# Running 23 expert pieces ahead of the last scatters in a spiking-attention and mixture-of-experts block

**Profile.** The page is one execution under the profiler, slowest core; times in us unless marked ns, Lnnn a source line. Parts: engine busy times, 40 slices in busy tenths (PEclk is TensorE's granted clock), DMA queues, the critical chain, the costliest instruction groups (busy, mean ns, idle before and its releaser), DMA issues.

```text
span 520.6 us, 9746 instructions
## 1 busy us (share of the span) xinstructions
PE 343.4 (66%) x2634; PEld 287.9 (55%) x2634; DVE 384.2 (74%) x1382; ACT 287.0 (55%) x683; POOL 212.9 (41%) x233
## 2 busy tenths in 40 slices
PE   2566766554785475533210899999999999999100
PEld 2344434332463253222100799999999999999100
DVE  5688799999789879999881466666666666665196
ACT  3457575676564736444221466666666666666073
POOL 3000000073560074636776055655556555555300
PEclk9876667677558556755555799999999999999755
DMA  6901011121111122212292222222222222221399
GB/s 168 299 16 24 8 23 17 17 57 48 44 54 17 17 58 57 57 47 57 65 283 62 71 73 74 83 76 75 70 83 68 74 76 69 77 75 37 100 350 304
DMA packets 62150, 43.37 MB, mean 83 GB/s; under 512 B 29057, under 2 KB 56745, under 8 KB 62096
## 3 DMA queue, kind: packets, MB, share of 16 engines
q1 hardware_dynamic: 53648, 28.85, 21.0%
q0 software_dynamic: 6720, 12.97, 8.0%
q10 hardware_dynamic: 1728, 0.94, 0.7%
HBM read 22.09 MB, written 19.91 MB: 81 GB/s over the span
## 4 chain that ended last, share of the span: by engine, by line
PE 50%; DVE 31%; ACT 5%; issue 4%; DMA 4%; POOL 4%; ACTq 1%; POOLq 0%; DVEq 0%; SPq 0%
PE PS L1245 19%; PE PS L1234 5%; PE PS L1235 5%; DVE U L929 5%; PE PS L1236 5%; PE PS L1088 5%; DVE VV L921 5%; DVE H_all L911 5%; POOL by_expert L443 4%; PE PS L1159 3%; PE PS L1221 2%; DVE stats L659 2%; DVE X L1052 2%; PE PS L1110 2%; ACT XN L492 2%
## 5 line engine op out<-in xcount | busy, mean ns | idle before, releaser
L443 POOL DMA_INDIRECT by_expert<-XG,place x98 | 97.9, 999 | 180.8 <-DVE place L820 152.4
L459 POOL DMA_INDIRECT by_token<-osp,target x112 | 110.2, 984 | 93.8 <-issue 79.4
L1245 PE MATMUL PS<-w_now,hid 128*128 128x128 f32 x896 | 108.8, 275 | 0.0
L1245 PEld LDWEIGHTS PS<-w_now,hid 128*128 128x128 f32 x896 | 104.7, 192 | 0.0
L593 ACT ACTIVATE hid<-PS,b1c 128x256 f32<-128x256 f32 x224 | 88.3, 476 | 21.3 <-PE PS L1236 16.8
L599 ACT ACTIVATE w_now<-W_s 128x512 f32 x56 | 35.4, 632 | 61.3 <-PE PS L1245 61.1
L1234 PE MATMUL PS<-rows_high,w_high 128*128 128x256 f32 x224 | 68.5, 306 | 0.8 <-DVE rows_low L1008 0.4
L1235 PE MATMUL PS<-rows_low,w_high 128*128 128x256 f32 x224 | 63.7, 284 | 0.0
L1236 PE MATMUL PS<-rows_high,w_low 128*128 128x256 f32 x224 | 63.6, 284 | 0.0
L1024 DVE TENSOR_TENSOR osp<-PS,b2b 128x256 f32<-128x256 f32 x56 | 23.7, 424 | 51.5 <-PE PS L1245 51.5
L1088 PE MATMUL PS<-xT,wT 128*128 128x392 f32 x96 | 61.1, 767 | 0.7 <-ACT xT L503 0.7
(11 more groups left out here) (168 smaller groups left out, 572.5 us busy)
## 6 DMA issues: line engine op xcount, KB each, us to landing
rows_in<-by_expert SPq DMA_DIRECT2D x56, 130.0 KB, 2.1
X<-in_x SPq DMA_DIRECT2D x7, 448.0 KB, 6.2
out<-X SPq DMA_DIRECT2D x7, 448.0 KB, 5.7
xT<-by_token SPq DMA_DIRECT2D x3, 896.0 KB, 7.5
H_all<-in_L_ffn_W SPq DMA_DIRECT2D x1, 2048.0 KB, 10.3
by_token<-osp,target POOLq DMA_INDIRECT x112
H_all<-by_token SPq DMA_DIRECT2D x2, 896.0 KB, 11.9
W_s<-by_token SPq DMA_DIRECT2D x2, 896.0 KB, 11.8
```

Of the source, the lines that this page charges most:

```text
L443: pool.indirect_dma_start(by_expert, bass.IndirectOffsetOnAxis(ap=place[g % SENDING][:, k, r:r + 1], axis=0), XG[g % SENDING][:, r, :], No ...
L459: pool.indirect_dma_start(by_token, bass.IndirectOffsetOnAxis(ap=target[b][:, a:a + 1], axis=0), rows_out[b][:, a, :], None, bounds_check= ...
L1245: m = pe.matmul(PS[:, 4 + b % 2, a * 128:a * 128 + 128], hid[b % 2][:, hb, a * 128:a * 128 + 128], w2_now[b % 2][:, hb * C:hb * C + C], st ...
```

**Starting point.**

| | us |
|---|---|
| median of 3 runs | 524.42 (523.46 to 524.61) |
| profiled execution, its own time | 522.35 |
| span in the profile | 520.6 |
| PE busy | 343.4 (66% of the span) |
| DVE busy | 384.2 (74%) |
| ACT busy | 287.0 (55%) |
| POOL busy | 212.9 (41%) |

**Computes.**

```python
x = x + conv(ln_c(x))       # spiking attention: q, k, v, y and out each pass a LIF neuron along time
t = x + ffn(ln_t(x))        # ffn: 8 experts, 2 for each token
def ffn(xt):
    gate = softmax(xt @ Wg)
    topv, topi = top_k(gate, 2)                     # the two experts of a token
    out = 0
    for e in range(8):
        h = gelu(xt @ W1[e] + b1[e])                # 128 -> 512
        out += (h @ W2[e] + b2[e]) * score[:, e]    # 512 -> 128
    return out
```

**Change tried.** 23 pieces (`EARLY`) are found as soon as the first four gate groups are ranked: 30 tiles give 7680 rows, of which at most 255 for each expert stay outside full pieces. `early_pieces` counts them on DVE at the start of slot 16, before the output neurons of that slot. SP then fetches pieces 0 to 3 behind the landing of these four groups, before it reshapes the last block, and goes on with the others. Steps 0 to 9 stand at ten points of slots 16 to 19 (`STEP_AT`) on DVE, PE and ACT; steps 10, 11 and 12 come right after the slots, with the count of the remaining 33 pieces between and behind them; the fetch of piece 23 waits for all scatters. POOL gets the sends of pieces 0 to 8 between the scatters of the last four groups.

What this needs besides: `W1` is loaded in four parts into `xT` during slots 11 to 14 instead of in one part into `H_all` after the slots; the counting tables move from `VY` into `xT`; `b1` is turned in slot 4; the up products use PSUM banks 2 to 5, and up to piece 12 one bank each serves the turns and the down products (two from then on), so the turn of a piece waits until DVE has read the piece before; the two late output products use bank 7; the exponents of the gate run behind the last Gelu; the padding rows are written after fetch 14 on SP and after piece 11 on ACT.

```diff
+    EARLY_GATES = 4
+    EARLY = -(-(2 * 128 * GATE_CUTS[EARLY_GATES] - E * (ROWS - 1)) // ROWS)
...
+    PAD_AT = 15
+
+    STEP_AT = {(16, 20): 0, (17, 9): 1, (17, 15): 2, (17, 21): 3, (18, 9): 4, (18, 15): 5, (18, 21): 6,
+               (19, 9): 7, (19, 15): 8, (19, 21): 9}
...
+    ONE_BANK = 12
...
-        spare = VY[:].rearrange("p n b -> p (n b)")
+        spare = xT[:, E * HID:TOK]
-        W1_s = H_all[:].rearrange("p i w s n -> p (i w s n)")[:, 0:E * HID].rearrange("p (e h) -> p e h", e=E)
+        W1_s = xT[:, 0:E * HID].rearrange("p (e h) -> p e h", e=E)
...
+            def fetch(j):
+
+                start = sp.value_load(piece_start[0:1, j:j + 1], min_val=0, max_val=E * CAP)
+                sp.wait_ge(piece_read, j + 1)
+                sp.dma_start(rows_in[j % DEEP][:], by_expert[bass.ds(start, ROWS), :]
+                             .rearrange("(p a) c -> p a c", a=HALVES)).then_inc(piece_in[j % DEEP], 16)
...
+            for i in range(BLOCKS - 1):
                 reshape_y(i)
-            sp.wait_ge(osp_ready, BLOCKS)
-            sp.dma_start(W1_s, W1.rearrange("e c h -> c e h")).then_inc(w1_in, 16)
-
+                if 0 <= i - W1_FROM < 4:
+                    load_w1(i - W1_FROM)
+            sp.wait_ge(pieces_ready, 1)
+            scattered_until(EARLY_GATES)
+            for j in range(DEEP):
+                fetch(j)
+            reshape_y(BLOCKS - 1)
+            for j in range(DEEP, PAD_AT):
+                fetch(j)
             sp.wait_ge(region_ready, 1)
...
+            for j in range(PAD_AT, EARLY):
+                fetch(j)
+            sp.wait_ge(pieces_ready, 2)
...
+            scattered_until(GATES)
+            for j in range(EARLY, PIECES):
+                fetch(j)
...
+                for r in range(GATED[g][1] - GATED[g][0]):
+                    for j, at in sent_at.items():
+                        if at == r:
+                            send(j)
...
+                    steps_now = [k - 1 for k in steps_in(slot - 1)[-1:] + steps_in(slot)[:-1] if k]
+                    n = GATED[g][1] - GATED[g][0]
+                    scatter(g, {j: 1 + i * (n - 1) // len(steps_now) for i, j in enumerate(steps_now)})
+            for j in range(max(STEP_AT.values()), PIECES):
+                send(j)
...
+            def set_w2(j):
+                b = j % 2
+                if j in (0, EARLY):
+                    act.wait_ge(pieces_ready, 2 if j else 1)
+                e = expert_on_act(j)
+                act.wait_ge(down_done, j + 1)
+                nc.scalar.activation(w2_now[b],
+                                     W2_s[:].rearrange("p e b c -> p (e b c)")[:, bass.ds(e * HB * C, HB * C)],
+                                     ACT.Copy).then_inc(w2_set, 1)
+
+            def piece_on_act(j):
+                if j == 0:
+                    act.wait_ge(b1_copied, 1)
+                set_w2(j)
+                gelu(j)
...
+                late_steps = steps_in(slot) if slot > BLOCKS else []
+                for k in late_steps[:1]:
+                    piece_on_act(k)
...
+                for k in late_steps[1:2]:
+                    piece_on_act(k)
                 if slot >= 0:
                     for x_ in norms(slot):
                         normalise(*x_)
                 for it in ring[slot][1]:
                     copy_item(it)
+                for k in late_steps[2:] if slot > BLOCKS else steps_in(slot):
+                    piece_on_act(k)
...
+                if (slot, point) in STEP_AT:
+                    piece_step(STEP_AT[slot, point])
...
+            def next_piece(j):
+
+                set_up(j + AHEAD, (j + AHEAD) % DEEP)
+                add_b2(j, j % DEEP)
+                set_target(j + AHEAD, (j + AHEAD) % DEEP, (j + AHEAD) // DEEP)
+
+            def piece_step(k):
+
+                if k == 0:
+                    v.wait_ge(w1_in, 16 * 4)
+                    for j in range(AHEAD):
+                        set_up(j, j)
+                    for j in range(AHEAD):
+                        rows_up(j, j)
+                        rows_down(j, j)
+                        set_target(j, j, 0)
+                else:
+                    next_piece(k - 1)
+
...
+            def early_pieces():
+
+                count_pieces(ROWS - 1)
+                add_up(count1[:, 1], early_upto[:])
+                find_experts(0, EARLY, early_upto[:])
+                chain(v.tensor_scalar(count1[:, 3], count1[:, 1], -float(ROWS), float(CAP), ALU.mult, ALU.add))
+                find_starts(0, EARLY, count1[:, 3])
+                v.tensor_copy(piece_start[:, 0:EARLY], piece_f[:, 1, 0:EARLY]).then_inc(pieces_ready, 1)
+                v.wait_ge(pieces_ready, 1)
...
+            step = max(STEP_AT.values())
+            piece_step(step + 1)
+            count_pieces(0)
+            early_rows()
+            piece_step(step + 2)
+            later_pieces()
+            piece_step(step + 3)
+            later_starts()
             v.tensor_tensor(below[:], below[:], bc(ln[:, 1, 5, :]), ALU.mult).then_inc(gate_scaled, 1)
             v.tensor_tensor(below2[:, 0], below2[:, 0], ln[:, 1, 5, :], ALU.mult).then_inc(gate_scaled, 1)
-
...
+            def turn_piece(j, b, n):
+                pe.wait_ge(piece_in[b], 16 * (n + 1))
+                if j:
+
+                    pe.wait_ge(piece_copied, 2 * (j - 1 if j <= ONE_BANK else j - 2) + 2)
+                else:
+                    pe.wait_ge(ring_copied, min(TAIL_ITEMS))
...
+                pe.wait_ge(rows_ready, j + 2 if j <= ONE_BANK else j + 1)
...
+                late_steps = steps_in(slot)
+                for k in late_steps[:-1]:
+                    piece_products(k)
                 for it in ring[slot][1]:
                     ring_item(it)
+                for k in late_steps[-1:]:
+                    piece_products(k)
```

More of the change, by code:

```diff
@@ L150, in metaformer_block, with ring_bank @@
             item_rank[it] = len(item_rank)
+    RING, KVT_BANK, KV_BANK, Y_BANK, GATE_BANK, OUT_BANK, UP_BANK = 0, 2, 3, 5, 6, 7, 2
+    slot_items = {s: sum(len(ring[i][0] + ring[i][1]) for i in range(-1, s)) for s in range(-1, END)}
+    TAIL_ITEMS = [item_rank[it] for s in range(BLOCKS, END) for it in ring[s][0] + ring[s][1]]
+    def ring_bank(n):
+        return OUT_BANK if n in TAIL_ITEMS else RING + n % 2
     ctx = ExitStack()
@@ L1070, in ring_item @@
                 n = item_rank[item]
-                bank = PS[:, RING + n % 2, :]
-                if n >= 2:
+                bank = PS[:, ring_bank(n), :]
+                if n in TAIL_ITEMS:
+                    pe.wait_ge(ring_copied, n)
+                    pe.wait_ge(res_added, sum(norm2_slot[i] <= b + LAG - 1 for i in range(GATES)))
+                elif n >= 2:
                     pe.wait_ge(ring_copied, n - 1)
@@ L1136, in turn_out @@
                     pe.wait_ge(res_added, g)
+                tail = [n for n in TAIL_ITEMS if n < slot_items[norm2_slot[g]]]
+                if tail:
+                    pe.wait_ge(ring_copied, max(tail) + 1)
                 k0, k1 = GATED[g]
@@ new lines, in up @@
+            def up(j, b):
+                pe.wait_ge(piece_copied, 2 * j + 2)
+                if j:
+                    pe.wait_ge(gelu_done, HB * j)
+                else:
+                    pe.wait_ge(y_copied, BLOCKS)
+                for hb in range(HB):
+                    cols = slice(hb * 128, hb * 128 + 128)
+                    high, low = w1_high[b % 2][:, cols], w1_low[b % 2][:, cols]
+                    rows, rows_l = rows_high[b % 2][:], rows_low[b % 2][:]
+                    pe.matmul(PS[:, UP_BANK + hb, 0:ROWS], high, rows, start=True, stop=False)
+                    pe.matmul(PS[:, UP_BANK + hb, 0:ROWS], high, rows_l, start=False, stop=False)
+                    pe.matmul(PS[:, UP_BANK + hb, 0:ROWS], low, rows, start=False, stop=True).then_inc(up_done, 1)
@@ new lines, in down @@
+            def down(j, b, last=False):
+                if last:
+                    pe.wait_ge(gelu_done, HB * (j + 1))
+                pe.wait_ge(rows_ready, j + 2 if j <= ONE_BANK else j + 1)
+                if j == ONE_BANK + 1:
+                    pe.wait_ge(filled_ready, GATES)
+                for a in range(HALVES):
+                    for hb in range(HB):
+                        m = pe.matmul(PS[:, down_bank(j), a * 128:a * 128 + 128], hid[b % 2][:, hb, a * 128:a * 128 + 128],
+                                      w2_now[b % 2][:, hb * C:hb * C + C], start=(hb == 0), stop=(hb == HB - 1))
+                m.then_inc(down_done, 1)
@@ L1202, in _ @@
                         logits1(g)
+                if slot == B1_SLOT:
+                    pe.wait_ge(ffn_in, 16 * 3)
+                    pe.wait_ge(share1_ready, sum(at < B1_SLOT for at in share1_slot.values()))
+                    pe.transpose(PS[:, GATE_BANK, 0:E * HB], b1r[:], identf[0:E * HB, 0:E * HB]).then_inc(b1_turned, 1)
                 for g in gate_group(slot, 0):
```

323 lines of the change are left out of this document (160 added, 163 removed).

**Estimate beforehand.** POOL's scatters bound the stretch ahead of the loop, PE the loop. Terms on DVE put the last ranking at 312.8; 24.9 more ends step 14 at 337.7 against 341.5: 3.8 gained, median 520.6 us, range 511 to 529.

**Effect.** Faster: a run takes 1.1% less time than it did.

The changed kernel takes 518.19 us, median of seven runs (515.99 to 519.38); the kernel before, run beside it, 523.46 (521.83 to 524.61). The ratio is 0.9894, with a 95% interval of 0.9872 to 0.9917: 1.1% faster, about 5.3 us, against a forecast of 3.8. The profiled execution after, 515.99 with a span of 514.1, is the shortest of its seven, so its gaps to the profile of before are about 1 us larger than those of the medians.

A forecast was written before the change was run, and what follows sets the result against it.

The forecast's parts named there:

- up product ahead of the count: Start of slot 17: piece 0's up products on PE precede the count product; 0.9 of 2.73 us stays uncovered.
- nine steps, DVE's own: Steps 1 to 9 in slots 17 to 19: 2.7 us each on DVE, 24.3 in all (20.2 to 30.6).
- wait for PE, three first steps: First step of slots 17, 18, 19: DVE's add waits for PE's down products, 3.2 us each, 9.6 in all.
- ACT: Middle step of each slot: Gelu table reloaded after a Sqrt, delaying DVE by 1.0 us in all (0 to 2.5).
- from R to send 9 landed: Behind the ranking: POOL's 8 scatters, send 8 and send 9 take 16.3 us until piece 13's target can go.
- R: Time at which DVE has ranked the last group: 266.24 us before, forecast 312.8 after.
- DVE's loss to it: Step 12: DVE's steps 10 to 12 with late counts take 12.4 us, so 3.9 are lost waiting for send 9.
- Rival 1: Slots: PE keeps its full clock, the three waits are 1.5 each; 10.9 us gained, 513.5; chance 0.27.
- Rival 2: Slots: PE at half clock through each slot's first two steps; 8.9 us lost, 533.3; chance 0.19.
- Rival 3: Third step of each slot: table loads make it wait 1.2 us longer; 3.6 less gained, 524.2; chance 0.09.
- Rival 4: POOL is the bound: sends wait for late adds, scatters behind them wait too; 524.6 us; chance 0.07.
- its two covers: Behind the slots: padding on ACT and SP falls into the wait for send 9; uncovered, each costs 2 to 4.5 us.

The follow-up runs named there:

- e5: Changed kernel plus 16 unread matmuls of 256 columns between output turning and logits on TensorE in slots 17, 18, 19; 513.41 us, 0.9812 of the kernel before.
- e4: Changed kernel with TensorE's first step of slots 17, 18 and 19 moved ahead of the logits; 509.80 us, 0.9757 of the kernel before.
- e1: Changed kernel with POOL's sends 9 and 10 moved among the last group's scatters, behind send 8; 516.04 us, 0.9876 of the kernel before.
- e9: Changed kernel with only the padding given out one transfer per step, order of sends unchanged; 520.50 us, 0.9949 of the kernel before.
- e12: Changed kernel with first steps ahead of logits, sends 8 to 15 among last scatters, padding spread, late counts in nine parts ahead of the add; 502.98 us.

**Why the prediction was right, step by step.**

The forecast was a sum over DVE and then POOL. Each term beside its measure in the profile after:

| term | forecast | measured |
|---|---|---|
| early count | 4.5 | 4.2 (231.71 to 235.88) |
| step 0 on DVE | 6.3 | 6.0 (243.37 to 249.34) |
| up product ahead of the count | 0.9 | 0.3 |
| nine steps, DVE's own | 24.3 | 23.9 (step by step) |
| wait for PE, three first steps | 9.6 | 9.9 (3.02, 4.02, 2.87) |
| ACT | 1.0 | 1.1 (step 9) |
| less waiting elsewhere in the slots | none | -1.3 (what is left to 44.1) |
| added ahead of the ranking's end | 46.6 | 44.1 |
| from R to send 9 landed | 16.3 | 17.4 |
| DVE's loss to it | 3.9 | 4.1 |
| from R to the end of step 14 | 24.9 | 25.4 |

The ranking's end moved by 43.1 (the cast to `region_end` from 265.93 to 309.03); the early count began 1.05 sooner than slot 16 did before, which is no work of the change, so 44.1 were added. R is 0.3 behind that cast in both, 309.3 after. The mechanism held at every step: DVE pays for the steps in the slots, the mean clock of the first step lies between its two levels, and send 9 is next behind the blocks. DVE's own part of a step, read from the end of the operation ahead to the start of the one behind, without the waits named, is 2.65 where 2.7 was taken: of the register load 0.34 to 0.57 shows, not up to 0.98 as in the earlier trace rows. The term that the sum lacks is the slots' own waiting. Before, DVE's idle pieces there add up to 2.7, after, outside the steps, to 1.3; the two largest of before are gone (timeline of DVE before, slots 16 and 19):

```profile
238.42 0.18 DVE L709 RECIPROCAL ln<-ln 128x3 f32<-128x3 f32 x1 [0.53 <-ACT ln L479]
...
261.94 0.19 DVE L754 TENSOR_REDUCE gate<-PS 128x4 f32<-128x32 f32 x1 [0.54 <-PE PS L1173]
```

These 1.3, with the 0.6 of the up product, the 0.4 of the nine steps and the 0.3 each of the count and step 0, less the 0.4 that the waits for PE and ACT came out longer, make the added time 2.5 less than forecast; the tail took 0.5 back. In the tail two misses partly cancel: send 9 landed 1.1 later, and step 14 ran at 1.00 in 3.5 where 4.2 was taken. With the 1.05 these lead from 3.8 to the 6.7 of the profiled executions; without it, to 5.8, near the 5.3 of the medians.

**The rivals.** Rival 1, TensorE at full clock through the slots, did not happen, and e5 is that case made on purpose: waits of 1.5 as priced, the gain over the change 4.8 against 5.1 for the three waits. Rival 2, half clock through the second step, fell: 259 to 264 ran at 1.00. Rival 3, a dearer table load, fell: the load in slot 17's second step begins 0.06 after the end of the copy ahead of it and shows 1.28, and the Gelu begins 0.01 after its end (timeline of ACT after):

```profile
260.91 0.63 ACT L636 ACTIVATE w_now<-W_s 128x512 f32 x1 [0.36 <-issue]
261.60 1.28 ACT L627 ACT_TABLE_LOAD   x1
262.89 1.57 ACT L627 ACTIVATE hid<-PS,b1c 128x256 f32<-128x256 f32 x4
```

The drain of about 1.38 that the Trainium skill counts on top ("ScalarE: Activation LUTs", "What ACT_TABLE_LOAD costs") is not in these rows: where ScalarE waits beside a load, here and in e4, it waits for a named operand. The row that the prediction read against it could not tell, since ScalarE had been idle for 7.03 ahead of that load. Rival 4, POOL as the bound, was true in its place (send 9, DVE's 4.14) but not in its size; POOL's early sends did come late (idle up to 3.76 ahead of one), and the scatters behind them still met the last group nearly in time, the first of its eight at 309.69, 0.4 behind R.

**What the prediction did not see** is that its two covers hid each other. It put the padding at nothing because the wait for send 9 hides it, and priced it at 2 to 4.5 without that cover; e1 found 2.78. But it did not ask what becomes of the clock when the padding goes, which e9 showed. And the price of the change's place, DVE's wait in each slot's first step, was taken as given: e4 shows that 7.3 us of the kernel's time lay in the order of two blocks of code on TensorE.

**What to carry to other kernels.**

When work is put between the steps of a full engine, price what it adds there against what it takes behind: here nine steps cost 34 and saved 31, and the gain came from a start that no longer waits for a queue. TensorE, working in bursts, cost the slots twice here, 4.6 in its late start and 5.3 in its clock; look first for an order in which its idle time and its late start are the same place, as in e4. And what hides beside a wait has to be priced before that wait is removed: removing one alone gained about half (e1), removing the other alone lost (e9).

**What the runs showed of the hardware.**

- Matmuls that nobody reads made a kernel 4.8 us faster: 16 of 256 columns in each of three slots, in idle time, and the granted clock in the step behind them, 0.54 to 0.73 in the change, was 1.00 (e5).
- Removing transfers from one engine was followed by a slower step on another: with the padding spread, step 14 ran at 0.54, in 6.1 in place of 3.5 (e9). The idle pieces ahead do not sort by length: behind 2.86 (step 13 of the change) and 2.89 (step 14 of e4) the up products began at the lower level, behind 2.78 (step 13 of e1) and 3.05 (step 14 of the change) they ran at 1.00.
- A register load on DVE shows as 0.34 to 0.57 idle in steps 1 to 9 of the change; in e12, where a part of the counts stands ahead of it, the operation behind it comes 0.77 to 0.85 late.
- POOL's issues of 0.95 to 1.00 stretch to between 1.2 and 1.5 now and then (1.33 at 321.48 after); what makes them is not shown. The way from R to the landing took 1.1 longer than at the pace of the earlier trace rows: 0.7 are such longer issues, 0.4 that POOL still had a scatter of the group before.
